# Attention scores from pair planes of keys: a second gather on GpSimd, and the output copy on VectorE

### What does this kernel compute?

```python
def _atrous_attn(q, k, v, num_heads, r):
    B, C, H, W = q.shape
    hd = C // num_heads
    scale = hd ** (-0.5)
    qh = q.reshape(B, num_heads, hd, H, W)
    kp = _unfold3(k, r).reshape(B, num_heads, hd, 9, H, W)
    attn = jax.nn.softmax(jnp.einsum('bnchw,bnckhw->bnkhw', qh, kp) * scale, axis=2)
    vp = _unfold3(v, r).reshape(B, num_heads, hd, 9, H, W)
    out = jnp.einsum('bnkhw,bnckhw->bnchw', attn, vp)
    return out.reshape(B, C, H, W).transpose(0, 2, 3, 1)
...
n1 = _ln(tx, ln1_w, ln1_b)
t1 = tx + _window_attn(n1, qkv1_w, proj1_w, proj1_b, NUM_HEADS, 1)
t2 = tx + _window_attn(n1, qkv2_w, proj2_w, proj2_b, NUM_HEADS, 2)
t3 = tx + _window_attn(n1, qkv3_w, proj3_w, proj3_b, NUM_HEADS, 3)
...
tr = tr + _mlp(_ln(tr, ln2_w, ln2_b), ...)
```

### What was edited?

Keys are kept in four planes, one for each pair of heads: partitions 0 to 63 hold the high halves of a pair's 64 channels, 64 to 127 the low halves. Two gathers a block read them: one of all 128 partitions into `kb`, one of the high halves into the top of `kw`, whose lower partitions hold a constant mask and the -1 rows for the maximum. The queries are laid out to match, in `qe` (high halves, one-hot rows of the mask, row 96 to 99 for the maximum) and `qf` (low halves over the high part of `kb`, high halves over its low part). So the mask matmul is gone, the scores are four matmuls of 96 rows, and the transposed scores are eight matmuls of 128 columns in place of six of 256 and four of 128. The maximum is turned into the scores' own bank and is copied by ScalarE, broadcast over four pairs, into `qe`; VectorE, which did the copy of the maximum, copies the turned output in ScalarE's place. The high and low halves of a key task take two instructions on each of the two engines. Query tasks come one turn earlier, and a strip's queries go by 16 transfers as before, 12 of them after the second task.

```diff
+MAXROW = 96
+MAX_SCALE = 2.0 ** -15
+FAR = 57344.0
...
-            slots[st.index][1] = [Task("q", STRIPS[st.index + 1].r, st.index + 1, 0)]
-            slots[st.index][2] = [Task("q", STRIPS[st.index + 1].r, st.index + 1, 1)]
+            slots[st.index][0] = [Task("q", STRIPS[st.index + 1].r, st.index + 1, 0)]
+            slots[st.index][1] = [Task("q", STRIPS[st.index + 1].r, st.index + 1, 1)]
...
-        keys = sb("keys", [P, 2, CT, KH_, KW_], F16)
-        room = sb("room", [P, 2 * 2 * CT * NBMAX * 4 * NQ // 2])
-        work = sb("work", [P, NV * VROW + 2 * 2 * VROW + 2 * 512 + 2 * 512 + 2 * PAIRS * HD + 2 * CHUNK + NKB * 2 * CT * NK // 2 + CT * NBMAX * NQ])
-        QW = 2 * CT * NBMAX * 4 * NQ // 2
-        qd = [room[:, i * QW:(i + 1) * QW].bitcast(F16).rearrange("p (s t i h q) -> p s t i h q", s=2, t=CT, i=NBMAX, h=4) for i in range(2)]
+        keys = sb("keys", [P, PAIRS, KH_, KW_], F16)
...
+        QW = PAIRS * NBMAX * 2 * NQ // 2
+        qe = [room[:, 2 * i * QW:(2 * i + 1) * QW].bitcast(F16).rearrange("p (j i n) -> p j i n", j=PAIRS, i=NBMAX) for i in range(2)]
+        qf = [room[:, (2 * i + 1) * QW:(2 * i + 2) * QW].bitcast(F16).rearrange("p (j h i q) -> p j h i q", j=PAIRS, h=2, i=NBMAX) for i in range(2)]
...
+        KBW = PAIRS * NK // 2
+        kb, kw = [[work[:, o + (s * NKB + i) * KBW:o + (s * NKB + i + 1) * KBW].bitcast(F16).rearrange("p (j n) -> p j n", j=PAIRS) for i in range(NKB)]
+                  for s in range(2)]
...
-                n = len(STRIPS[task.at].blocks)
-                for h in range(4):
-                    hp = slice(HD * h, HD * h + HD)
-                    for s in range(2):
-                        sp.dma_start(qd[task.at % 2][hp, s, task.part, 0:n, h, :], qs[task.part][hp, s, 0:n, :]).then_inc(q_in[task.part], 16)
+                n, i, t = len(STRIPS[task.at].blocks), task.at % 2, task.part
+                for u in range(2):
+                    for h in range(2):
+                        a = 64 * u + HD * h
+                        sp.dma_start(qe[i][HD * h:HD * h + HD, 2 * t + u, 0:n, h * NQ:(h + 1) * NQ], qs[a:a + HD, t, 0, 0:n, :]).then_inc(q_in[t], 16)
+                if t:
+                    for u in range(2):
+                        for h in range(2):
+                            for s in range(2):
+                                a, to = 64 * u + HD * h, 64 * (s ^ 1) + HD * h
+                                sp.dma_start(qf[i][to:to + HD, u:PAIRS:2, h, 0:n, :], qs[a:a + HD, :, s, 0:n, :]).then_inc(q_in[t], 16)
...
-                nc.gpsimd.tensor_copy(kb[n % NKB].rearrange("p m (y x) -> p m y x", y=KB),
-                                      keys[:, :, :, y:y + reach:st_.r, x0:x0 + reach:st_.r].rearrange("p s t y x -> p (s t) y x")).then_inc(kb_in, 1)
+                nc.gpsimd.tensor_copy(kb[n % NKB].rearrange("p j (y x) -> p j y x", y=KB),
+                                      keys[:, :, y:y + reach:st_.r, x0:x0 + reach:st_.r])
+                last = nc.gpsimd.tensor_copy(kw[n % NKB][0:64].rearrange("p j (y x) -> p j y x", y=KB),
+                                             keys[0:64, :, y:y + reach:st_.r, x0:x0 + reach:st_.r])
+                last.then_inc(kb_in, 1)
...
-                q, kk, bk = qd[t_ % 2], kb[n % NKB], bank[n % 2]
+                q, bk = qe[t_ % 2], bank[n % 2]
                 if blk.turn == 0:
                     for t in range(CT):
-                        pe.wait_ge(q_in[t], (strips_before(b, t_) + 1) * 128 + START)
+                        pe.wait_ge(q_in[t], (strips_before(b, t_) + 1) * Q_DMAS[t] + START)
+                    if n == 0:
+                        pe.wait_ge(hot_in, (b + 1) * 32)
                 pe.wait_ge(kb_in, nth(b, n + 1))
-                pe.wait_ge(max_done, nth(b, max(n - 1, 0)))
-                mm(bk[:, 0:4 * NK], pair_b[:], mask_b[:], start=True, stop=False)
+                pe.wait_ge(mt_copied, nth(b, max(n - 1, 0)))
                 for j in range(PAIRS):
-                    t, u = j // 2, j % 2
-                    last = mm(bk[:, j * NK:(j + 1) * NK], q[:, 0, t, blk.turn, 2 * u:2 * u + 2, :].rearrange("p h q -> p (h q)"),
-                              kk[:, t, :], start=False, stop=(j == PAIRS - 1))
+                    last = mm(bk[:, j * NK:(j + 1) * NK], q[0:MAXROW, j, blk.turn, :], kw[n % NKB][0:MAXROW, j, :], start=(j == 0), stop=(j == PAIRS - 1))
                 last.then_inc(s_ready, 1)
 
             def turn_max(b, n):
                 pe.wait_ge(max_done, nth(b, n + 1))
-                pe.wait_ge(at_copied, nth(b, max(n - 3, 0)))
-                pe.wait_ge(mt_copied, nth(b, n))
-                nc.tensor.transpose(bank[7][:, 128:128 + P // 2].bitcast(BF16), mx[:, n % 2, :], identb[:]).then_inc(mt_ready, 1)
+                nc.tensor.transpose(bank[n % 2][:, 448:448 + P // 2].bitcast(BF16), mx[:, n % 2, :], identb[:]).then_inc(mt_ready, 1)
 
             def scores_t(b, blk):
 
                 n, t_ = blk.index, blk.strip.index
-                q, kk, bk = qd[t_ % 2], kb[n % NKB], bank[4 + n % 2]
+                bk = bank[4 + n % 2]
                 pe.wait_ge(exp_done, nth(b, max(n - 1, 0)))
-                for t in range(CT):
-                    for m, (s0, s1) in enumerate([(0, 0), (0, 1), (1, 0)]):
-                        mm(bk[0:NK, t * 256:(t + 1) * 256], kk[:, s0 * CT + t, :], q[:, s1, t, blk.turn].rearrange("p h q -> p (h q)"),
-                           start=(t == 0 and m == 0), stop=False)
+                for j in range(PAIRS):
+                    mm(bk[0:NK, j * P:(j + 1) * P], kb[n % NKB][:, j, :], qf[t_ % 2][:, j, :, blk.turn, :], start=(j == 0), stop=False)
                 pe.wait_ge(mt_copied, nth(b, n + 1))
                 for j in range(PAIRS):
-                    last = mm(bk[0:NK, j * P:(j + 1) * P], left_b[:, j, :], right_b[:, n % 2, :], start=False, stop=(j == PAIRS - 1))
+                    last = mm(bk[0:NK, j * P:(j + 1) * P], kw[n % NKB][:, j, :], qe[t_ % 2][:, j, blk.turn, :], start=False, stop=(j == PAIRS - 1))
                 last.then_inc(st_ready, 1)
...
-                pe.wait_ge(mt_copied, nth(b, min(n + 4, NB)))
...
+                    if 0 <= n - 1 < NB:
+                        turn_max(b, n - 1)
...
-                        turn_max(b, n - 1)
...
+            v.tensor_copy(hot[64:80, :], cc("hot")[64:80, :])
+            for i in range(NKB):
+                v.tensor_copy(kw[i][64:P].rearrange("p j n -> p (j n)"), cc("under")[64:P, :])
...
-                v.tensor_reduce(mx[:, n % 2, 0:PAIRS], bank[n % 2][:, 0:4 * NK].rearrange("p (j n) -> p j n", j=PAIRS), AX_X, ALU.max).then_inc(max_done, 1)
-            def copy_max(b, n):
-                dve.wait_ge(mt_ready, nth(b, n + 1))
-                dve.wait_ge(st_ready, nth(b, max(n - 1, 0)))
-                v.tensor_copy(right_b[0:PAIRS, n % 2, :], bank[7][0:PAIRS, 128:128 + P // 2].bitcast(BF16)).then_inc(mt_copied, 1)
+                v.tensor_reduce(mx[:, n % 2, MAXROW:MAXROW + PAIRS], bank[n % 2][:, 0:4 * NK].rearrange("p (j n) -> p j n", j=PAIRS), AX_X, ALU.max).then_inc(max_done, 1)
...
+            def copy_out(b, blk):
+                st_, n = blk.strip, blk.index
+                dve.wait_ge(at_ready, nth(b, n + 1))
+                if blk.turn == 0 and st_.index:
+                    for t in range(CT):
+                        task = FIND["p", 0, st_.index - 1, t]
+                        dve.wait_ge(made[task.index % 2], bank_count(b, task))
+                a = blk.col + blk.skip * st_.r
+                v.tensor_copy(attn[:, :, :, a:blk.col + (QB - 1) * st_.r + 1:st_.r],
+                   bank[7][:, 0:P].rearrange("p (e y x) -> p e y x", e=2, y=QB)[:, :, :, blk.skip:]).then_inc(at_copied, 1)
...
-                    hi, lo = (keys[:, s, task.part, y:y + CH_ROWS, HALO:HALO + W] for s in range(2))
-                    last = v.tensor_tensor(lo, from_[:, :].rearrange("p (r w) -> p r w", w=W), hi, ALU.subtract)
+                    for u in range(2):
+                        plane = keys[:, 2 * task.part + u, y:y + CH_ROWS, HALO:HALO + W]
+                        last = v.tensor_tensor(plane[64:P], from_[64 * u:64 * u + 64, :].rearrange("p (r w) -> p r w", w=W), plane[0:64], ALU.subtract)
...
-                    if 0 <= n - 2 < NB:
-                        copy_max(b, n - 2)
...
+                        copy_out(b, BLOCKS[n - 5])
...
+            def copy_max(b, blk):
+                n = blk.index
+                act.wait_ge(mt_ready, nth(b, n + 1))
+                fn(qe[blk.strip.index % 2][MAXROW:MAXROW + PAIRS, :, blk.turn, :],
+                   bank[n % 2][MAXROW:MAXROW + PAIRS, 448:448 + P // 2].bitcast(BF16).unsqueeze(1).to_broadcast([PAIRS, PAIRS, P]),
+                   ACT.Copy, scale=MAX_SCALE).then_inc(mt_copied, 1)
...
-                    last = fn(keys[:, 0, task.part, y:y + CH_ROWS, HALO:HALO + W], from_[:, :].rearrange("p (r w) -> p r w", w=W), ACT.Copy)
+                    for u in range(2):
```

(88 more changed lines are left out.)

### What does the profiler show before the change?

One profiled execution on the slowest core, in us unless ns is written; L12 is line 12 of the kernel. 1 busy time (PEld: TensorE's weight loads), 2 busy tenths in 40 slices (PEclk: granted clock), 3 DMA queues, 4 the chain that ended last, 5 costly groups with the idle time before them and its releaser, 6 DMA issues.

```text
span 5297.4 us, 118755 instructions
## 1 busy us (share of the span) xinstructions
PE 4646.8 (88%) x37700; PEld 2951.2 (56%) x37700; DVE 3554.5 (67%) x7981; ACT 2506.6 (47%) x4824; POOL 2379.1 (45%) x2785
## 2 busy tenths in 40 slices
PE   3989999699598999979958999987986899998897
PEld 2467777344246777733424777763433477776343
DVE  4556666599655666669955566667994566665798
ACT  0245555455234555545523555554552355555454
POOL 0025556366203555646610455554660145555565
PEclk6999999899799999989979999998997999999898
DMA  3043333100104333200011333330001233332000
GB/s 145 2 90 69 75 68 68 37 24 24 54 14 88 69 77 65 62 34 32 24 46 28 85 70 77 64 79 13 24 24 46 45 81 68 77 64 69 12 32 21
DMA packets 632624, 284.23 MB, mean 54 GB/s; under 512 B 474244, under 2 KB 611456, under 8 KB 628480
## 3 DMA queue, kind: packets, MB, share of 16 engines
q1 hardware_dynamic: 632064, 277.22, 21.7%
HBM read 148.19 MB, written 74.07 MB: 42 GB/s over the span
## 4 chain that ended last, share of the span: by engine, by line
PE 76%; DVE 9%; issue 5%; ACT 4%; POOL 3%; DMA 2%; SPq 1%; DVEq 0%; POOLq 0%; ACTq 0%
PE bank L781 9%; PE bank L828 8%; PE bank L926 7%; PE bank L813 7%; PE bank L939 6%; PE bank L795 6%; PE bank L910 5%; PE bank L819 4%; DVE bank L1252 4%; PE bank L785 3%; PE bank L761 2%; PE bank L764 2%; PE bank L803 2%; PE bank L730 2%; PE bank L749 2%
## 5 line engine op out<-in xcount | busy, mean ns | idle before, releaser
L627 POOL TENSOR_TENSOR work<-work 100x512 f16<-100x512 f32 x836 | 965.9, 1155 | 1368.0 <-ACT work L1324 1155.7
L1252 DVE SCALAR_TENSOR_TENSOR bank<-keys,dw_w,bank 128x512 f32<-128x512 f32 (+2 forms) x1696 | 1175.1, 704 | 96.4 <-PE bank L926 43.9
L1126 DVE TENSOR_REDUCE mx<-bank 128x4 bf16<-128x400 f32 x836 | 476.6, 570 | 528.7 <-PE bank L764 507.9
L1323 ACT ACTIVATE work<-bank 100x512 f16<-100x512 f32 x836 | 499.3, 597 | 468.8 <-PE bank L785 468.3
L781 PE MATMUL bank<-room,work 128*100 128x256 f16 x5016 | 687.0, 273 | 0.0
L828 PE MATMUL bank<-n,qkv_w 128*128 128x512 f16 x2352 | 577.4, 383 | 41.6 <-DVE n L1120 40.6
L781 PEld LDWEIGHTS bank<-room,work 128*100 128x100 f16 x5016 | 589.1, 131 | 0.1
L939 PE MATMUL bank<-room,keys 128*128 128x512 f16 (+2 forms) x1728 | 418.7, 384 | 155.5 <-POOL room L577 149.0
L926 PE MATMUL bank<-keys,room 128*128 128x512 f16 (+1 forms) x2304 | 542.4, 381 | 12.2 <-POOL keys L570 11.8
L1141 DVE TENSOR_TENSOR work<-bank,rec 64x128 f32<-64x128 f32 x1672 | 482.0, 288 | 40.7 <-DVE rec L1136 0.2
L1324 ACT ACTIVATE work<-bank 100x512 f32<-100x512 f32 x836 | 494.0, 591 | 0.0
(11 more groups left out here) (154 smaller groups left out, 7517.8 us busy)
## 6 DMA issues: line engine op xcount, KB each, us to landing
work<-vimg SPq DMA_DIRECT2D x836, 101.6 KB
vimg<-work SPq DMA_DIRECT2D x384, 130.0 KB, 2.5
room<-work SPq DMA_DIRECT2D x1024, 32.0 KB, 2.0
room<-work SPq DMA_DIRECT2D x576, 36.0 KB, 2.1
g<-x_dram SPq DMA_DIRECT2D x8, 2048.0 KB, 9.7
room<-x_dram SPq DMA_DIRECT2D x56, 256.0 KB, 3.0
out_dram<-room SPq DMA_DIRECT2D x56, 256.0 KB, 2.2
room<-diag_halves SPq DMA_DIRECT2D x4, 1536.0 KB, 10.2
```

Of the source, the lines that this page charges most:

```text
L627: nc.gpsimd.tensor_tensor(ph[n % 2][:, 1], pb[n % 2], ph[n % 2][:, 0], ALU.subtract).then_inc(weights_low, 1)
L1252: last = v.scalar_tensor_tensor(sums, win, dw_w[:, m, k:k + 1], sums, ALU.mult, ALU.add)
L1323: fn(ph[n % 2][:, 0], bank[4 + n % 2][0:NK, :], ACT.Exp, scale=HD ** -0.5)
```

### How long did it take before?

| what | value |
|---|---|
| median of 3 runs | 5303.61 us (5300.51 to 5306.52) |
| the profiled execution, its own time | 5299.2 us |
| the profiled execution, its span | 5297.4 us |
| mean granted TensorE clock | 0.941 of full speed |
| TensorE busy | 4646.8 us, 88% |
| VectorE busy | 3554.5 us, 67% |
| ScalarE busy | 2506.6 us, 47% |
| GpSimd busy | 2379.1 us, 45% |
| exponentials of ScalarE, two a block | 597 and 591 ns |
| maximum of a block on VectorE | 570 ns |
| normalising on VectorE, two a block | 288 ns each |
| copy of the turned output on ScalarE | 296 ns |
| high half of a key task on ScalarE, low half on VectorE (one each) | 604 and 694 ns |
| DMA packets | 632624, of them 474244 under 512 B |

### Did it help?

Faster: a run takes 2.5% less time than it did.

The changed kernel takes 5169.03 us (median of 4 runs, 5166.48 to 5171.89) against 5303.85 us before (median of 4 runs): a ratio of 0.9746, with a 95% interval of 0.9729 to 0.9763, or 134.8 us less.

A forecast was written before the change was run, and what follows sets the result against it. TensorE was taken as the limit, except in bare turns, bound by GpSimd's 2.21 us a block. About 60 us gained and 16 given back made a net 45 us an image, 180 in all: 5125 us, range 4960 to 5290.

The forecast's parts named there:

- the term of 0.61 us: TensorE in every block: the removed and replaced matmuls save 0.61 us, 510 us over 836 blocks if TensorE stays the limit.
- the eight matmuls at 0.44 us: TensorE, transposed scores: eight new matmuls of 128 columns take twice the 0.22 us of four, 0.44 us a block.
- turns with a task or projections: Some 110 task turns and 25 projection turns an image give 0.4 to 0.5 us each, about 60 us.
- bare turns: Turns without a task become about 2.3 us from 2.13; some 80 an image give back 0.2 each, 16 us.
- turns with a key task: These save less than the about 0.5 us of other task turns, as ScalarE's and VectorE's halves double.
- GpSimd's 2.21 us a block: GpSimd's 1.156 + 0.527 us a block plus a second gather make 2.21 us, the limit in bare turns.
- The engines can drift further apart: Low weights wait for exponentials and the weighing for them, so engines can't drift far apart; bare turns reach about 2.3 us.
- Projection turns: Some 25 projection turns an image give 0.4 to 0.5 us each.
- VectorE 0.1 us more: The exchange of copies between ScalarE and VectorE was reckoned to add 0.1 us to VectorE's work.
- Task turns: Turns with a task keep most of the 0.61 us saving, about 0.5 us, with a key task less.
- The clock: A TensorE with gaps may lose clock: it had 0.90 where busy for 76.53 of 100 us.
- The loop feared as the way to slower: GpSimd's 2.21 us and ScalarE's copy of the maximum form a serial 3.3 us a block; kernel about 5430 us.

### Why was the prediction right in its direction and near in its size, and where it missed?

The main cause of the measured 134.8 us is TensorE's shorter turn (a turn is one step of the block pipeline). The masked scores lose a matmul and the transposed scores go from ten matmuls to eight small ones, 0.61 us less a block; a turn with a task falls from 3.09 to 2.50 us. With 0.66 us of such matmuls put back the kernel took 5436.53 us, 267.5 more (one run), and TensorE was busy for 98.71 of 100 us again. That much of the forecast held: the term of 0.61 us, the eight matmuls at 0.44 us, and the undisturbed task turn that keeps nearly all of it. The time came out at 5169.03 us against 5125 forecast (range 4960 to 5290): 134.8 us gained of about 180.

That the size is near is in part luck, as three misses nearly cancel. Per image, turns with a task or projections were to give 60 us and gave 34; bare turns, those without either, were to give back 16 and gave 17 more; the fill, the tasks ahead of the first block, was to cost nothing and cost 16.

- **The fill was left out of the sum.** The forecast knew that the high and low halves of a key task double on ScalarE and VectorE, and charged it only to turns with a key task. Ahead of the first block 16 key tasks and 16 value tasks run with nothing else. After five key tasks they come key and value by turns, so one of two banks takes only keys; it is free again only after matmuls, two high and two low halves, 4.21 us later. The fill went from 54.4 to 70.4 us an image, 64 us in four images. With one high and one low instruction there it took 54.7 us, and the kernel 5108.79.
- **Bare turns don't give back, they gain.** The forecast had them rise to 2.3 us on GpSimd's 2.21 us a block. They fell from 2.09 to 1.90; 0.10 of that is one long wait for a transfer of values, which fell in a bare turn before and falls in a value turn after, so the gain proper is about 9 us of the 17. GpSimd's three instructions come round in 2.11 us when it has no gap, and it is the limit only where bare turns stand in a long row; elsewhere the lag is made up in the task turns beside them, where TensorE needs 2.50, and the bare turn behind two value turns takes 1.56. Without the second gather the kernel took 5150.9 us: the gather costs 18.1 us in all. The engines can drift further apart than the forecast held.
- **Projection turns kept almost nothing.** 0.4 to 0.5 us each was forecast; they went from 6.59 to 6.47 us with a task and from 5.38 to 5.48 alone (one of these eight took 7.03; their median went from 5.36 to 5.28). The projection needs the last turned output of the strip, and its copy had moved to VectorE, behind the normalising. The forecast weighed the move by engine time (VectorE 0.1 us more) and not by its place in VectorE's order. With the copy back on ScalarE the turns took 6.07 and 4.76 us and the kernel 5151.34 us. So this part of the change cost 17.7 us.
- **Task turns kept less than 0.5 us on average.** Key and query turns gained 0.40, value turns 0.21, or 0.43 without the long wait just named: the median of either gained 0.59 to 0.60. In value turns nearly all of the excess over the median is two waits of TensorE behind transfers of values, 11.0 us an image; key turns wait for GpSimd (3.9 us an image), for VectorE's normalising (3.3) and for a task bank that VectorE's low halves free late (2.4).
- **The clock** had no term in the sum. It was a small one: 1.00 in mid-attention with TensorE at 92.90 of 100 us, 0.933 over the whole run against 0.941.
- **The loop feared as the way to slower** joined GpSimd to the copy of the maximum, behind a task's high halves and ahead of the next scores, at 3.3 us a block, a figure for which the forecast gives no sum. It did not form as a whole: task turns run at 2.50 us. Its half on ScalarE is there all the same, and it is TensorE's largest wait: 37.4 of 72 us in the turns of an image, 26 without the two waits behind transfers. Bare turns behind a key or query turn rose from 1.84 to 2.13 us, and half of the 26 us stand behind a key task's two high halves. With the two copies exchanged (that of the maximum on VectorE) the kernel took 5294.88 us, and all of the gain but 0.1% was gone; about 24 of the 38 us that an image's turns then lost came with a granted clock of 0.94 against 0.99, and the rest from TensorE's waits for VectorE.

What wasn't separated: how much of a bare turn's 1.72 to 1.80 us is ScalarE's three instructions. A fourth of 0.28 us on ScalarE lengthened the mean bare turn by 0.10, and taking away a gather hardly moved it, which points to ScalarE; no run lightened ScalarE. Nor did a run put the query tasks back by one turn, or the wait for the bank that maximum and output had shared.

### What carries over to other kernels?

When work is taken from the busiest engine of a pipeline, sum the gain by kinds of turn, with what each kind waits for, and not by one figure for all: here about 127 us an image were taken from TensorE in the turns (208 times 0.61), and 51 arrived. When turns are sorted into kinds, look for single long waits first; one of them moved half a kind's gain here. Look also at the stretches where the changed tasks run alone: a bank that is filled by one engine and emptied by two others in sequence is a loop, and doubling the emptying made that loop the limit and cost 64 us, while giving both banks keys and values in turn brought 28.6 of them back for no work. A copy moved to another engine has to be judged by what stands before it in that engine's order and by who waits for it, not by its duration.

### What did the runs show of the hardware that was not expected?

- An instruction over half the partitions, or over four, cost what it cost over all: 531 and 532 ns for GpSimd's gathers of 128 and 64 partitions, 590 ns for ScalarE's copy of 4 x 512 against 597 for its exponential of 100 x 512. The same copy took VectorE 430 ns.
- GpSimd's instructions overlapped a little when they stood back to back: 1.15, 0.55 and 0.55 us repeated every 2.11 us.
- Eight float16 matmuls of 128 columns followed each other at 55 ns (0.22 us for four) at full clock, though the records show about 219 ns for one: costs have to be read from starts, not from a record's length.
- The granted clock fell in one form of this kernel and not in another with the same matmuls: with the two copies exchanged it was 0.94 in the second image's turns and TensorE's busy time 532.54 us, against 0.99 and 508.06 us.
